# Query splitting moved from VectorE to TensorE and ScalarE, and later transfers, in a two-layer attention and mixture-of-experts kernel

### Which function is being tuned?

```python
x = x + L0_xattn(layernorm(x), ctx)    # q = xn @ Wq; k, v from ctx; softmax(q k * SCALE) v @ Wp + bp
x = x + L0_ffn(layernorm(x))           # 16 experts of width 256, ReLU, top 2 by logits, softmax over the two
x = x + L1_xattn(layernorm(x), ctx)    # q = xn @ Wq.T + bq; masks over keys and queries; softmax; no projection
x = x + L1_ffn(layernorm(x))           # 8 experts of width 512, GELU, top 2, capacity 256
```

### What was edited?

For query tiles from the third on, the product stays in its PSUM bank and TensorE subtracts there: it adds minus the identity (`less`) times the high part, later times the middle part, into the same bank, and ScalarE copies the bank to bfloat16 after each step (`rest`, `q_middle`, `q_low`). VectorE's subtractions remain for the first two tiles only. In layer 1 the bias is added by three matmuls of one row each, with the bias split in three bfloat16 parts (`query_bias`), and the query mask is taken into the scale and shift of the normalized rows (`live_columns`, `live_scale`), so that VectorE's biased query goes. In layer 0 TensorE's router for a sequence comes behind the next round's first scores, and VectorE takes the first maximum of a round ahead of the logits. SyncE asks for layer 0's expert weights and the filling of xs1 from round 2 on (two pairs in rounds 2 and 5), for the first clears one round later, for the filling of ys1 in the expert phase, and for layer 1's second query tile at block 60 instead of behind block 61.

```diff
 # SyncE
-                if b % 2:
-                    i = b // 2
-                    sp.dma_start(ys1[...], m.zero).then_inc(sem.filled, 16)
+            def empty_rows(i):
+                sp.dma_start(ys1[...], m.zero).then_inc(sem.filled, 16)
 ...
                 if i == 0:
                     load_x(3)
                     k_rows(0, B // 2, B)
+                if i == 1:
                     clear(0, 0)
                     clear(0, 1)
-                if i == 1:
 ...
+            def weight_pairs(L, i):
+                for b in ((), (), (0, 1), (2,), (3,), (4, 5), (6,), (7,))[i]:
+                    ffn_weights(L, b)
+                    fill(L, b)
-            steps(0, [(q_rows, 2), (ffn_weights, 0), (fill, 0), (later, None)], first=0, end=B)
+            steps(0, [(q_rows, 2), (later, None), (weight_pairs, None)], first=0, end=B)
 ...
+                if J in (2, 6, 10, 14):
+                    empty_rows(J // 4)
                 if J == 54:
                     q_rows(1, 0)
+                if J == 60:
+                    q_rows(1, 1)
                 if J % NBH % 4 == 3 or J % NBH == NBH - 1:
                     keep_results(J)
-                if J == NB0 - 1:
-                    q_rows(1, 1)
 # TensorE
+            def live_columns():
+                after_read("PM")
+                read["PM"] = (sem.lc_ok, 1)
+                for t in range(NT):
+                    i = mm(PM[:, t:t + 1], m.keep[:, t // QT, t % QT * P:(t % QT + 1) * P], m.onesb[0:S2, 0:1])
+                i.then_inc(sem.lc_ps, 1)
 ...
-                read["PJ"] = (sem.qf_ok, b + 1) if L else (sem.qr_ok, n + 1)
-                mm(PJ[:, 0:S], wq[L][:], m.xnT[:, n % 2, :]).then_inc(sem.q_ps, 1)
+                read["PJ"] = (sem.qr_ok, n + 1) if n < 2 else (sem.ql_ok, n + 1)
+                if n == B:
+                    pe.wait_ge(sem.bq_ok, 1)
+                i = mm(PJ[:, 0:S], wq[L][:], m.xnT[:, n % 2, :], start=True, stop=(L == 0), skip_group_check=True)
+                i = i if L == 0 else [mm(PJ[:, 0:S], m.bqs[:, part, :], m.live[0:1, b, :], start=False, stop=(part == 2),
+                                         skip_group_check=True) for part in range(3)][-1]
+                i.then_inc(sem.q_ps, 1)
+            def rest(L, b, part):
+                n = B * L + b
+                if n == 2 and part == 0:
+                    pe.wait_ge(sem.less_ok, 1)
+                pe.wait_ge([sem.qh_ok, sem.qm_ok][part], n + 1)
+                mm(PJ[:, 0:S], m.less[:], [m.qh, m.qm][part][:, n % 2, :], start=False, stop=True,
+                   skip_group_check=True).then_inc(sem.rest_ps, 1)
 ...
                 if L == 0:
-                    return [(scores_T, 0, 0), (scores, 1, 0), (scores, 1, 1), (xn_transpose, 2), (scores_T, 0, 1), (q_product, 2),
-                            (scores, 1, 2), (att_transpose, -1), (scores_T, 0, 2), (ranks, -2), (scores, 1, 3),
+                    return [(scores_T, 0, 0), (scores, 1, 0), (router, -2), (scores, 1, 1), (xn_transpose, 2), (scores_T, 0, 1), (q_product, 2),
+                            (scores, 1, 2), (att_transpose, -1), (rest, 2, 0), (scores_T, 0, 2), (ranks, -2), (rest, 2, 1), (scores, 1, 3),
                             (project, -1), (scores_T, 0, 3), (first_half, -2), (max_transpose, 1), (values, 0), (warm_rows, None),
-                            (o_transpose, 0), (xl_transpose, -1), (router, -1)]
+                            (o_transpose, 0), (xl_transpose, -1)]
                 return [(scores_T, 0, 0), (scores, 1, 0), (xn_transpose, 2), (scores_T, 0, 1), (scores, 1, 1), (q_product, 2),
-                        (scores, 1, 2), (scores_T, 0, 2), (warm_rows, None), (scores_T, 0, 3), (scores, 1, 3), (ranks, -2),
+                        (scores, 1, 2), (rest, 2, 0), (scores_T, 0, 2), (warm_rows, None), (rest, 2, 1), (scores_T, 0, 3),
+                        (scores, 1, 3), (ranks, -2),
 # VectorE
+            def live_columns():
+                dve.wait_ge(sem.lc_ps, 1)
+                ts(m.lc[:], PM[:, 0:NT].rearrange("p (b t) -> p b t", b=B), 1.0, None, ALU.min).then_inc(sem.lc_ok, 1)
+                dve.wait_ge(sem.lc_ok, 1)
+            def query_bias():
+                bh, bm, bl = (m.bqs[:, part, :] for part in range(3))
+                then(copy(bh, m.bqf[:]))
+                then(tt(m.bqf[:], m.bqf[:], bh, ALU.subtract))
+                then(copy(bm, m.bqf[:]))
+                then(tt(m.bqf[:], m.bqf[:], bm, ALU.subtract))
+                copy(bl, m.bqf[:]).then_inc(sem.bq_ok, 1)
-            def bias_query(b): ...
+            def live_scale(b):
+                p = b % 2
+                at["scale"] = mark(tt(m.rl[:, p, :], m.rs[:, 0, p, :], m.lc[:, b, :], ALU.mult))
 ...
+                if on(scored):
+                    maximum(0, scored, 0)
                 if on(done_):
                     logits(done_)
 ...
-                if on(scored):
-                    maximum(0, scored, 0)
-                if on(query):
-                    rest_query(0, query)      # and low_query(0, query), and all three in layer 1
 # ScalarE
+                if n < 2:
                     act.wait_ge(sem.qr_ok, n + 1)
                     copy(m.qm[:, n % 2, :], m.qr[:, n % 2, :]).then_inc(sem.qm_ok, 1)
+                else:
+                    act.wait_ge(sem.rest_ps, 2 * n - 3)
+                    copy(m.qm[:, n % 2, :], PJ[:, 0:S]).then_inc(sem.qm_ok, 1)
+            def q_low(L, b):
+                n = B * L + b
+                act.wait_ge(sem.rest_ps, 2 * n - 2)
+                copy(m.ql[:, n % 2, :], PJ[:, 0:S]).then_inc(sem.ql_ok, 1)
```

More of the change, by code:

```diff
@@ L66, in tensors @@
     m.identb = sb("identb", [P, P], BF16)
+    m.less = sb("less", [P, P], BF16)
     m.upper = sb("upper", [P, P], BF16)
@@ L87, in tensors @@
     m.bp = sb("bp", [P, P])
-    m.bq = sb("bq", [P, 1])
+    m.bqf = sb("bqf", [1, P])
+    m.bqs = sb("bqs", [1, 3, P], BF16)
+    m.lc = sb("lc", [P, B, QT])
+    m.rl = sb("rl", [P, 2, QT])
     m.bk = sb("bk", [P, 1])
@@ L127, in tensors @@
     m.xnT = sb("xnT", [P, 2, S])
-    m.qf = sb("qf", [P, 2, S])
     m.qr = sb("qr", [P, 2, S])
@@ L245, in mixture_kernel @@
         sem.q_ps = ctx.enter_context(nc.semaphore("q_ps"))
-        sem.qf_ok = ctx.enter_context(nc.semaphore("qf_ok"))
         sem.qh_ok = ctx.enter_context(nc.semaphore("qh_ok"))
+        sem.bq_ok = ctx.enter_context(nc.semaphore("bq_ok"))
+        sem.lc_ps = ctx.enter_context(nc.semaphore("lc_ps"))
+        sem.lc_ok = ctx.enter_context(nc.semaphore("lc_ok"))
+        sem.rest_ps = ctx.enter_context(nc.semaphore("rest_ps"))
+        sem.less_ok = ctx.enter_context(nc.semaphore("less_ok"))
         sem.qr_ok = ctx.enter_context(nc.semaphore("qr_ok"))
@@ L395, in fill @@
                              m.padrow[:]).then_inc(sem.filled, 16)
-                if b % 2:
-                    i = b // 2
-                    sp.dma_start(ys1[i * 1024:(i + 1) * 1024, :].rearrange("(p r) d -> p (r d)", r=8),
-                                 m.zero).then_inc(sem.filled, 16)
+            def empty_rows(i):
+                sp.dma_start(ys1[i * 1024:(i + 1) * 1024, :].rearrange("(p r) d -> p (r d)", r=8),
+                             m.zero).then_inc(sem.filled, 16)
             def clear(h, part):
@@ L448, in later @@
                 if i == 2:
-                    for dst, src in ((m.bv[:], a["L1_xattn_bv"].partition_broadcast(P)), (m.bq[:], a["L1_xattn_bq"]),
+                    for dst, src in ((m.bv[:], a["L1_xattn_bv"].partition_broadcast(P)), (m.bqf[:], a["L1_xattn_bq"]),
                                      (wq[1][:], a["L1_xattn_Wq"])):
@@ L798, in _ @@
             steps(0, order(0), first=0, end=B)
+            router(0, B - 2)
             def to_bank(J):
@@ L867, in _ @@
                     block_rows(1)
+                if s == 34:
+                    live_columns()
                 if s in (48, 54):
@@ L871, in _ @@
                     q_product(1, (s - 50) // 6)
+                if s in (52, 58):
+                    rest(1, (s - 52) // 6, 0)
+                if s in (54, 60):
+                    rest(1, (s - 54) // 6, 1)
             pe.wait_ge(sem.by_ok, NB0)
@@ L1156, in running @@
                     tt(m.s2[:, b % 3, :, 0:E], m.s1[:, n % 2, :, 0:E], m.oh[:, 2 * b + 1, :, 0:E], ALU.add).then_inc(sem.oh_ok, 1)
[L1158 to L1162, removed]
             def rest_query(L, b):
@@ L1166, in rest_query @@
                 dve.wait_ge(sem.qh_ok, n + 1)
-                tt(m.qr[:, n % 2, :], m.qf[:, n % 2, :] if L else PJ[:, 0:S], m.qh[:, n % 2, :], ALU.subtract).then_inc(sem.qr_ok, 1)
+                tt(m.qr[:, n % 2, :], PJ[:, 0:S], m.qh[:, n % 2, :], ALU.subtract).then_inc(sem.qr_ok, 1)
             def low_query(L, b):
@@ L1171, in low_query @@
                 dve.wait_ge(sem.qm_ok, n + 1)
-                if n >= 2:
-                    q_landed(dve, n - 2)
                 tt(m.ql[:, n % 2, :], m.qr[:, n % 2, :], m.qm[:, n % 2, :], ALU.subtract).then_inc(sem.ql_ok, 1)
```

(50 more changed lines are left out.)

### Where does the old version spend its time?

The page is one execution under the profiler, slowest core; times in us unless marked ns, Lnnn a source line. Parts: engine busy times, 40 slices in busy tenths (PEclk is TensorE's granted clock), DMA queues, the critical chain, the costliest instruction groups (busy, mean ns, idle before and its releaser), DMA issues.

```text
span 347.1 us, 7726 instructions
## 1 busy us (share of the span) xinstructions
PE 270.0 (78%) x2153; PEld 202.3 (58%) x2169; DVE 232.5 (67%) x945; ACT 181.6 (52%) x515; POOL 144.7 (42%) x176
## 2 busy tenths in 40 slices
PE   7488839888877979888999866788888649899600
PEld 2245526565555879677989634556655323799600
DVE  7867748888875767658867718999887840253324
ACT  2456725766555746556778525677664430565200
POOL 6350001445455440442771067515555774055510
PEclk9968978999999989999999989999999957999955
DMA  8432676777794233834664335634446112301147
GB/s 190 98 64 56 179 212 177 178 223 217 210 323 134 70 94 92 153 116 122 165 164 124 93 83 146 193 80 129 136 137 217 42 52 66 107 30 39 40 131 248
DMA packets 66906, 46.24 MB, mean 133 GB/s; under 512 B 8624, under 2 KB 62256, under 8 KB 66864
## 3 DMA queue, kind: packets, MB, share of 16 engines
q1 hardware_dynamic: 62048, 37.37, 38.8%
q0 software_dynamic: 3680, 7.71, 7.5%
q10 hardware_dynamic: 1136, 0.66, 1.0%
HBM read 22.01 MB, written 15.84 MB: 109 GB/s over the span
## 4 chain that ended last, share of the span: by engine, by line
PE 44%; DVE 24%; DMA 8%; SPq 8%; issue 7%; ACT 6%; DVEq 1%; POOL 1%; POOLq 0%; ACTq 0%
PE ps L826 8%; PE ps L817 7%; DVE mx L1022 5%; SPq L433 4%; PE ps L894 4%; PE ps L903 4%; PE ps L532 3%; DMA qst<-ql 2%; DMA w<-ys 2%; PE ps L725 2%; PE ps L807 2%; DVE xl L1231 2%; PE ps L628 2%; PE ps L666 2%; PE ps L681 1%
## 5 line engine op out<-in xcount | busy, mean ns | idle before, releaser
L1022 DVE TENSOR_REDUCE mx<-ps 128x8 bf16<-128x512 f32 x64 | 43.0, 683 | 13.3 <-PE ps L628 13.0
L1891 POOL DMA_INDIRECT xs<-xl,slot x32 | 31.5, 984 | 46.7 <-DVE slot L1193 38.7
L1927 POOL DMA_INDIRECT hT<-ys,yrow x32 | 33.4, 1044 | 33.5 <-issue 26.2
L1819 ACT ACTIVATE oT<-ps,b 128x128 f32<-128x128 f32 x124 | 38.8, 364 | 16.0 <-PE ps L817 14.6
L1728 ACT ACTIVATE pT<-ps 128x512 f32<-128x512 f32 x64 | 37.6, 593 | 16.9 <-PE ps L667 16.1
L826 PE MATMUL ps<-w,oT 128*128 x248 | 41.5, 291 | 0.9 <-ACT oT L1819 0.3
L817 PE MATMUL ps<-xbT,w1b 128*128 128x128 f32 x248 | 38.8, 279 | 1.2 <-DVE yb L1523 0.9
L1916 POOL DMA_INDIRECT xs<-xl,slot x32 | 31.7, 992 | 13.4 <-issue 7.9
L826 PEld LDWEIGHTS ps<-w,oT 128*128 128x128 f32 x248 | 32.8, 192 | 5.7 <-issue 4.8
L817 PEld LDWEIGHTS ps<-xbT,w1b 128*128 128x128 f32 x248 | 33.2, 195 | 2.5 <-ACT xbT L1663 1.8
L628 PE MATMUL ps<-kst,qst 128*128 128x128 bf16 x256 | 25.3, 231 | 9.3 <-DMA qst<-ql 6.2
(11 more groups left out here) (241 smaller groups left out, 622.9 us busy)
## 6 DMA issues: line engine op xcount, KB each, us to landing
w<-in_L_ffn_W SPq DMA_DIRECT2D x24, 256.0 KB
xb<-xs SPq DMA_DIRECT2D x62, 64.0 KB
ys<-yb SPq DMA_DIRECT2D x14, 256.0 KB
qst<-qh SPq DMA_DIRECT2D x45, 64.0 KB
w<-in_L_ffn_W SPq DMA_DIRECT2D x16, 128.0 KB
xs<-hT SPq DMA_DIRECT2D x4, 512.0 KB, 4.9
ys<-hT SPq DMA_DIRECT2D x4, 512.0 KB, 4.9
w<-ys SPq DMA_DIRECT2D x8, 256.0 KB, 6.4
```

Source lines behind the costliest of these rows:

```text
L1022: dve.tensor_reduce(m.mx[:, n % 2, u // 2, 8 * (u % 2):8 * (u % 2) + 8], PA[u % 2][:].rearrange("p (h k) -> p h k", h=8), AX.X, ALU.max).t ...
L1819: i = fn(m.h0[:, J % 2, g * P:(g + 1) * P], [PT_[0], PT_[1], PO][J % 3][:, g * P:(g + 1) * P], ACT.Relu, bias=m.b1_0[:, bass.ds(e, 1), g])
L1891: pool.indirect_dma_start(xs0[b // SPLIT], bass.IndirectOffsetOnAxis(ap=m.slot[:, 2 * b + t, k:k + 1], axis=0), m.xl[:, b % XLB, 0, t, 0:D ...
L1927: pool.indirect_dma_start(m.yl[:, b % 4, k, t, :], None, ys0[b // SPLIT], bass.IndirectOffsetOnAxis(ap=m.yrow[:, 2 * b + t, k:k + 1], axis=0),
```

### How long did it take before?

| | before |
|---|---|
| time, median of 3 runs | 345.64 us (345.32 to 347.68) |
| profiled execution: time, span | 348.94 us, 347.1 us |
| TensorE matmul busy | 270.0 us (78%) |
| VectorE busy | 232.5 us (67%) |
| ScalarE busy | 181.6 us (52%) |
| GpSimd busy | 144.7 us (42%) |
| mean granted TensorE clock | 0.923 of full speed |
| moved by DMA | 46.24 MB, 133 GB/s over the span |
| chain that ended last | PE 44%, DVE 24%, DMA 8%, SPq 8%, issue 7%, ACT 6% |

### What happened to the run time?

The kernel now needs 2.0% more time.

The change made the kernel slower: 353.33 us median of four runs (351.43 to 355.38) against 346.55 us for four runs of the kernel before, a ratio of 1.0198 with a 95% interval of 1.0114 to 1.0281. The profiled execution took 354.78 us, its span is 353.0 us.

A forecast was written before the change was run, and what follows sets the result against it. The prediction took the rounds as bounded by VectorE, TensorE close behind, and twice by query arrival. Gains of 4 + 4 + 3 + 3 = 14 us, less 2 us for waits, from 345.6 us gave 333.5 us, range 327 to 341.

The forecast's parts named there:

- premise that VectorE bounds the rounds: Where the change acts, rounds over sequences are bounded by VectorE with TensorE close behind, and twice by the stacked queries' arrival.
- price of 2 us for all the waits on ScalarE: Discount of 2 us from the 14 us sum, because TensorE now waits in order for ScalarE's copies.
- The earlier transfers: Layer 0's round 1: query arrival some 5 us earlier, worth 4 us; layer 1's start: second query tile 3 us sooner.
- VectorE's subtractions in layer 0: Two subtractions of 0.42 us leave VectorE in rounds with a query: 0.8 us in each of five rounds, 4 us.
- Layer 1's rounds: The biased query and both subtractions leave VectorE, 1.3 us against a small scale: 0.7 us in four rounds, 3 us.
- The way to slower: In-order waits cost 0.6 us in all fourteen rounds and the transfer stall returns a round later: 351 us; slower 0.05.

### Why was the prediction wrong?

It forecast 333.5 us (327 to 341) for a kernel of 345.6 us; the change took 353.33 us, a ratio of 1.0198 (1.0114 to 1.0281). The main cause: the split of the queries on TensorE costs more than the rest of the change brings. With the change's transfers, router order and first maximum, but the split left on VectorE, the kernel took 340.23 us (ratio 0.9779 to before), 13.1 us less than the change; with the split alone, and everything else as before, it took 362.75 us (1.0407). The split costs in two ways, each seen in a run that takes it away: TensorE, which takes its steps in order, waits for ScalarE's copy in the middle of its work, and it runs products that it did not have before. The step of the prediction that failed is its premise that VectorE bounds the rounds, so that work taken from VectorE shortens them; with it failed the price of 2 us for all the waits on ScalarE, and the sum has no term for the two tiles split inside the expert phase.

1. **The earlier transfers: right.** The forecast put 4 us on layer 0's stalled round and 3 us on the start of layer 1. The scores that had waited until 51.53 us started at 46.26 us, and transfers, router and first maximum together brought 347.53 - 340.23 = 7.3 us. In the traces of these two kernels the expert phase's first result comes 5.0 us sooner (107.23 against 112.24 us), and from the phase's last block to the first query product of layer 1's rounds 3.9 us less pass (6.48 against 10.39 us). The share of the router and of the maximum in the 5.0 us is open. A new wait of 1.36 us came two rounds later, where two weight pairs stand ahead of a query tile in SyncE's queue. The filling of ys1 inside the expert phase costs nothing that shows: from the first result to block 48, where it stands, 66.82 us passed with it and 68.74 us before (there with the granted clock at 0.66 from 125 to 130 us).

2. **VectorE's subtractions in layer 0: the step that 0.8 us of less VectorE work is 0.8 us of a shorter round failed.** With the transfers of the change, the first result of the expert phase came at 107.23 us with the subtractions on VectorE and at 107.24 us with the products on TensorE (in the run that keeps these products and undoes only the two tiles of the expert phase). The forecast gain of 4 us was 0. With the transfers of before, the split made a settled round longer, 10.19 us instead of 9.81. TensorE was busy 8.72 of 10 us in these rounds before and 9.33 after the change, while VectorE fell from 8.48 to 7.80.

3. **Layer 1's rounds: the sign was wrong.** The forecast read VectorE's 57.53 busy us in 72 as the limit and took 1.3 us of VectorE work out of a round for a gain of 0.7 us. VectorE's busy time fell by 10 us in that window, and each of the last three rounds grew from 9.12 to 10.20 us. With products that read a constant and wait for nothing such a round took 9.60 us, so the waits are 0.60 us of it; without the bias products it took 9.85 us, so these are 0.35 us; without both it took 9.18 us. So between the query product and the last maximum of a round the order of TensorE's steps counts. Before, a query tile was split beside TensorE, by VectorE and ScalarE; after, the same chain of copy and subtraction runs through the engine that has the scores to make.

4. **The two tiles inside the expert phase were left out of the sum.** Four subtracting products stand between blocks there, and the forecast gave them no term. Blocks 48 to 61 went from 15.94 to 21.38 us. With those two tiles split on VectorE again the blocks took 17.28 us, and the kernel 346.98 us, no different from before (0.9994, 0.9956 to 1.0032); with products that wait for nothing the blocks took 18.59 us. The Trainium skill says in "PSUM — Partial Sum Buffer", section "Engine vs sequencer instructions", that TensorE's matmuls start and complete in program order. The trace agrees: a transpose that needs no query starts at 183.48 us, right behind the subtracting product that had waited 0.48 us and started at 183.36 us.

5. **The three bias products had no price.** They take 0.43 us of a round of layer 1 on the chain that ended last, of which 0.35 us came back without them, and 1.1 us in the expert phase. The forecast counted "two small products" in a round of layer 0, and in layer 1 none.

6. **The way to slower was named and given 5 in 100.** Its waits, 0.6 us in all fourteen rounds, and a returned transfer stall came to 351 us, while the forecast itself took off only 2 us for the waits; they cost 2.8 us in the expert phase and 2.6 us in five rounds of layer 1. The size of a wait was right for layer 1's last rounds (0.60 us measured). That 351 lies near 353.33 is in part luck: the transfers brought more than the 3 us that it left them, and it has neither the bias products nor the expert phase's loss as terms. What should have raised its chance was in the trace before: TensorE at 57.00 busy us beside VectorE's 57.53, and a relay between TensorE and ScalarE in the order of every round.

Where the time went, from the traces of the change and of the kernel with the same transfers and the split on VectorE, whose spans are 14.7 us apart (353.0 and 338.3 us):

- 4.4 us lie ahead of the expert phase's first result (111.63 against 107.23 us). These are not shown to be the split's: the run that undoes only the two tiles, with the same products up to there, has its first result at 107.24 us.
- 1.3 us more come up to block 48, part of it still at the lower clock (0.59 granted from 110 to 113 us), and were not taken apart.
- 5.4 us come in blocks 48 to 61: 2.8 by the subtracting products' waits, 1.1 by the bias products, about 0.8 by the second tile's query product, which waits for ScalarE's third copy of the first tile, and 0.7 that were not taken apart.
- 3.3 us come in the five rounds between layer 1's first and last query product there (50.25 against 46.92 us). Without the waits these rounds took 47.61 us, without the bias products 48.36, without both 46.28.
- 0.2 us come behind them.

So 8.7 us are placed in the two stretches in which the split's own steps stand. The 4.4 us go with a fall of TensorE's granted clock in the profiled run (the last section has the rows). The change's two runs with the lower mean granted clock, 0.930 and 0.927, took 354.78 and 355.38 us, and the two with 0.947 and 0.939 took 351.43 and 351.89 us. Only one of the four has a trace, so how much of the 13.1 us between the medians is the clock stays open. It may be why the single undoings add up to more than both together: taking away the waits brought 6.9 us and taking away the bias products 6.5 us, but both 10.4 us.

### What carries over to other kernels?

Before a dependent step is moved to an engine, look at what stands behind it in that engine's order: a product that waits for another engine's copy holds up every product after it, whether or not they need it. Busy shares of two engines at 57 of 72 us do not say which one sets the round; follow the steps from the round's first product to its last on the timeline of both. A change made of several parts should be priced part by part: here one part brought 7.3 us and the other took 13 between the medians.

### What did the runs show of the hardware?

TensorE's granted clock fell to 0.50 of full speed (1.2 GHz, the lower of its two levels) around the end of layer 0's rounds in the profiled run of the change. In the same stretch it did not fall in the run of the kernel that differs only in two tiles of layer 1, long after it. Windows of the change (the granted clock is the third number from the end):

```profile
89.00:92.00 3.00, 1.95 (x24) 1.47 (x24) 3.00 (x15) 0.83 (x2) 0.84 (x2) 1.00 0.87 193
92.00:95.00 3.00, 2.41 (x19) 1.18 (x20) 1.60 (x11) 0.87 (x3) 0.98 (x1) 0.50 1.01 301
...
104.00:107.00 3.00, 2.31 (x10) 1.92 (x11) 1.61 (x5) 0.54 (x2) 2.24 (x3) 0.50 0.16 53
```

and of the kernel with the two tiles back on VectorE:

```profile
89.00:92.00 3.00, 1.95 (x24) 1.47 (x24) 3.00 (x13) 1.02 (x2) 1.01 (x2) 1.00 0.60 178
92.00:95.00 3.00, 2.37 (x23) 1.13 (x25) 2.09 (x14) 1.54 (x5) 0.80 (x1) 1.00 1.01 321
...
104.00:107.00 3.00, 2.61 (x21) 2.18 (x21) 1.09 (x6) 1.85 (x8) 1.95 (x2) 1.00 0.35 107
```

Ahead of the fall TensorE was busy 1.95 of 3.00 us in both. The expert phase's first result came at 111.63 us in the one and 107.24 us in the other: 4.4 us between two executions whose program is the same up to there. What decided it, these runs do not show. So the lead of layer 0's rounds is hardly seen in the change's own trace: at 111.63 us it stands only 0.61 us ahead of the kernel before.

A product over one row, the bias, is hardly shorter in the records than one over 128 rows: 268 ns (median) for 1x256 against 269 to 283 ns for 128x256, the subtracting products, in the change's trace, both bfloat16.
